# A graph network kernel: one gather in eighty fetched row by row from the sync queue, with small moves around it

**Trace summary.** How to read it: one execution, slowest core, us unless ns; L and a number is a source line. 1 busy time by engine, 2 the same in 40 slices (tenths; PEclk the granted TensorE clock), 3 DMA queues, 4 the chain that set the end, 5 groups by cost and what they waited for, 6 DMA issues and landing times.

```text
span 8421.7 us, 80135 instructions
## 1 busy us (share of the span) xinstructions
PE 5341.6 (63%) x15268; PEld 2661.0 (32%) x15268; DVE 3587.5 (43%) x4606; ACT 1767.1 (21%) x2866; POOL 6235.9 (74%) x6572
## 2 busy tenths in 40 slices
PE   6777777777777777777325555555555555555551
PEld 3333333333333333333212222222222222222220
DVE  5555555555555555555623333333333333333333
ACT  2111111111111111111112222222222222222220
POOL 2777777777777777777777777777777777777776
PEclk9655555555555555555555555555555555555555
DMA  2333333333333333333112222222222222222221
GB/s 75 92 92 92 92 93 92 93 92 93 92 92 92 92 92 92 92 92 93 49 51 79 79 79 79 79 79 80 79 79 79 79 79 79 79 79 79 79 79 50
DMA packets 475777, 695.67 MB, mean 83 GB/s; under 512 B 141072, under 2 KB 142764, under 8 KB 475504
## 3 DMA queue, kind: packets, MB, share of 16 engines
q1 hardware_dynamic: 265390, 480.09, 16.8%
q0 software_dynamic: 209792, 215.25, 12.2%
q10 hardware_dynamic: 578, 0.13, 0.0%
HBM read 373.74 MB, written 321.17 MB: 83 GB/s over the span
## 4 chain that ended last, share of the span: by engine, by line
POOL 62%; issue 26%; DMA 6%; PE 4%; DVE 1%; POOLq 1%; ACT 0%; ACTq 0%; DVEq 0%; SPq 0%
POOL got_sb L382 58%; DMA got_sb<-node_table,idx_sb 5%; PE psum L594 3%; POOL agg_sb L395 1%; POOL agg_sb L410 1%; POOL first_rows L403 1%; PE psum L574 0%; POOLq L191 0%; DVE idx_sb L820 0%; PE psum L563 0%; PE psum L590 0%; DVE msg_sb L837 0%; DMA b2n_row<-in_b2n 0%; POOLq L379 0%; DVE h_sb L751 0%
## 5 line engine op out<-in xcount | busy, mean ns | idle before, releaser
L382 POOL DMA_INDIRECT got_sb<-node_table,idx_sb x6256 | 5904.3, 944 | 2051.4 <-issue 1851.6
L594 PE MATMUL psum<-ident,got_sb 128*128 128x128 f32 x3128 | 870.2, 434 | 2026.0 <-DMA got_sb<-node_table,idx_sb 2026.0
L594 PEld LDWEIGHTS psum<-ident,got_sb 128*128 128x128 f32 x3128 | 559.5, 217 | 2703.1 <-issue 1372.2
L619 PE MATMUL psum<-hid_sb,W2e_sb 128*128 128x512 f32 x782 | 810.9, 1141 | 603.5 <-DVE hid_sb L763 603.5
L950 DVE TENSOR_TENSOR_SCAN first_sb<-psum,first_sb,eT_sb 128x512 f32<-128x512 f32 x390 | 500.1, 1282 | 1040.0 <-ACT eT_sb L522 1040.0
L594 PE MATMUL psum<-ident,run_sb 128*128 128x128 f32 x3128 | 829.1, 420 | 2.1 <-DVE run_sb L969 2.1
L957 DVE TENSOR_TENSOR hid_sb<-first_sb,psum 128x512 f32<-128x512 f32 x391 | 268.7, 687 | 1308.7 <-PE psum L594 1308.7
L615 PE MATMUL psum<-attr_sb,W1e_sb 64*128 64x512 f32 x782 | 808.8, 1136 | 5.0 <-DMA attr_sb<-in_attr_streams 5.0
L717 PE MATMUL psum<-act_sb,W_sb 128*128 128x512 f32 x782 | 748.6, 1061 | 0.1
L467 ACT ACTIVATE rows_sb<-psum 128x512 f32<-128x512 f32 x782 | 459.5, 588 | 1268.4 <-PE psum L594 1268.4
L528 ACT ACTIVATE act_sb<-hid_sb 128x512 f32<-128x512 f32 x391 | 246.0, 629 | 2135.3 <-DVE hid_sb L957 2135.3
(11 more groups left out here) (126 smaller groups left out, 3860.0 us busy)
## 6 DMA issues: line engine op xcount, KB each, us to landing
scan_rows<-rows_sb SPq DMA_DIRECT2D x782, 256.0 KB, 2.1
got_sb<-node_table,idx_sb POOLq DMA_INDIRECT x6256, 2.4
first_rows<-zeros SPq DMA_DIRECT2D x391, 256.0 KB
first_sb<-first_rows SPq DMA_DIRECT2D x391, 256.0 KB, 2.6
attr_sb<-in_attr_streams SPq DMA_DIRECT2D x391, 128.0 KB, 2.6
seg_sb<-same_row SPq DMA_DIRECT2D x1564, 1.0 KB
node_table<-agg_sb SPq DMA_DIRECT2D x10, 560.0 KB
agg_sb<-scan_rows,last_idx POOLq DMA_INDIRECT x200, 2.4
```

The lines of the kernel that those rows point to most:

```text
L382: pool.indirect_dma_start(got_sb[k][:, (2 * j + s) * D:(2 * j + s + 1) * D], None, table, bass.IndirectOffsetOnAxis(ap=idx_sb[k][:, s * J ...
L594: last = pe.transpose(bank[b][:, j * P:(j + 1) * P], rows(j), ident[:, :])
L619: pe.matmul(bank[1][:, :], W2e_sb[:, :], hid_sb[:, :], start=True, stop=True).then_inc(e_mm, 1)
```

**Starting point.**

| what | value |
|---|---|
| time, median of 3 runs | 8436.43 us (8435.91 to 8439.2) |
| the profiled execution, its own time | 8423.74 us |
| its span in the trace | 8421.7 us |
| busy: TensorE / VectorE / ScalarE / GpSimd | 63% / 43% / 21% / 74% |
| GpSimd's share of the chain that ended last | 62%, and 26% "issue" |
| the chain's largest line | the gathers of the two loops, 58% |
| DMA engines, mean busy share in the layer 0 loop | 0.32 |

**Reference program.**

```python
# x: 12500 x 64 nodes; src, dst: 400000 edges, sorted by dst; edge_attr: 400000 x 32
h = maximum(layernorm(x), 0)
x_t = leaky(h @ W1n + b1n) @ W2n + b2n            # node table of layer 0
e_t = leaky(edge_attr @ W1e + b1e) @ W2e + b2e
agg = segment_sum(x_t[src] * e_t * dp_scale, dst, 12500)
x = x + layernorm(h + agg * res_w) * gamma + beta
h = maximum(layernorm(x), 0)
f = concatenate([h[dst], h[src] - h[dst]], -1)    # layer 1
m = relu(f @ W1 + b1) @ W2 + b2
out = segment_max(m, dst, 12500)
x = x + where(isfinite(out), out, 0)
```

**Change tried.**

- In each loop the tiles go in 39 groups of ten, and one tile is left. In the tenth tile of a group GpSimd issues seven gathers in place of eight. The rows of the eighth are fetched by SP: 128 transfers of one row (256 bytes) each, with an address from a register that is loaded from an index table in SBUF, some 14 after each of nine tiles of the group, into a buffer of their own.
- SP issues the two rows of segment marks as one transfer; ScalarE issues the zero fill.
- In the first stage the segment marks are worked out two steps of the loop later and stored ahead of the last part of the table only; the wait for the constants of the node MLP on VectorE comes later.
- In the middle and end stages some small operands of VectorE are copied to PSUM first, the square of the layer norm goes to ScalarE, and one memset for all chunks replaces one in each chunk of the end stage.

```diff
+GT = 10
+ROW_SPLIT = (0, 14, 28, 42, 56, 70, 84, 98, 113, 128)
...
+            def fetch_rows(table, landed, g, part):
+                lo, hi = ROW_SPLIT[part], ROW_SPLIT[part + 1]
+                at = bass.at_runtime_partition(row_idx[0:1, lo:hi], g)
+                _, rows = nc.values_load_multi_w_load_instructions(
+                    at, engines=[mybir.EngineType.SP], min_val=0, max_val=N - 1,
...
+                for n, row in enumerate(rows):
+                    p = lo + n
+                    sp.dma_start(side_sb[p:p + 1, D:2 * D], table[bass.ds(row, 1), :]).then_inc(landed[p // 32], 16)
...
+                with sp.Fori(1, GR - 1) as i:
+                    for q in range(GT):
+                        t, u = i * GT + q, i * (GT // 2) + q // 2
+                        load(t + 2, u + 1, q % 2)
+                        store(t, u, q % 2)
+                        if q < GT - 2:
+                            rows(i, q + 1)
+                        if q == GT - 1:
+                            rows(i + 1, 0)
...
-                for s in range(2):
-                    sp.dma_start(seg_sb[k][s:s + 1, :], same_row[bass.ds(t * SC + s * SEAM, SC)].rearrange("(a n) -> a n", a=1)).then_inc(seg_in[k], 16)
+                sp.dma_start(seg_sb[k][0:2, :], both_streams(t)).then_inc(seg_in[k], 16)
...
             def store(t, u, k):
 
-                sp.dma_start(tile_rows(first_rows, t), zeros[:, :]).then_inc(zeroed, 16)
                 sp.wait_ge(rows_ready, t + 1)
...
                 for j in range(J):
                     for s in range(2):
+                        to = got_sb[k][:, (2 * j + s) * D:(2 * j + s + 1) * D]
+                        if q == GT - 1 and j == J - 1:
+                            if s == 1:
+                                continue
+                            to = side_sb[:, 0:D]
...
+            def zero_fill(t):
+                act.dma_start(tile_rows(first_rows, t), zeros[:, :]).then_inc(zeroed, 16)
...
+            def wait_rows(landed, side, k, g, q):
+                pe.wait_ge(landed[k], got_count(g, q))
+                if q == GT - 1:
+                    for part in side:
+                        pe.wait_ge(part, g * (32 * 16) + 32 * 16)
...
-            dve.wait_ge(node_const_in, 16 * N_NODE_CONSTS)
...
-                    if g == 3 and step >= 2:
-                        prepare(step - 2)
+                    if g == 3 and step >= NCH:
+                        prepare(step - NCH)
...
-                    link(V.tensor_tensor(ag, ag, over_d(coef_plan, c0), ALU.mult))
+                    link(V.tensor_tensor(ag, ag, over_d(mid_coef, c0), ALU.mult))
```

More of the change, by code:

```diff
@@ L29, in stream_sizes, with build @@
     return tiles, tiles * SC
-def build(nc, x, src_streams, dst, attr_streams, W1n, b1n, W2n, b2n, W1e, b1e, W2e, b2e,
+def build(nc, x, src_streams, src_rows, dst, attr_streams, W1n, b1n, W2n, b2n, W1e, b1e, W2e, b2e,
           res_w, dp_scale, gamma, beta, W1, b1, W2, b2, out):
@@ L47, in build @@
     H_LAST = HC - HT * (ST - 1)
+    GR = ST // GT
+    assert GT % 2 == 0 and ST == GR * GT + 1 and GR * P == src_rows.shape[0] * src_rows.shape[1] and len(ROW_SPLIT) == GT
     assert NC * NP == N and 2 * HC <= NC * D and NC % CH == 0 and CH == 5 * GB and HC * P == E
@@ L99, in build @@
             [plan[:, i, :] for i in range(10)]
+        mid = bank[6][0:NP, :]
+        mid_sum, mid_sd, mid_seam = mid[:, 0:CH], mid[:, CH:2 * CH], mid[:, D:2 * D]
+        mid_gamma, mid_beta = mid[:, 2 * D:3 * D], mid[:, 3 * D:4 * D]
+        mid_coef = mid[:, 4 * D:4 * D + NC]
+        end = bank[7][0:NP, :]
+        end_seam, end_low, end_any = end[:, 0:D], end[:, D:D + NC], end[:, D + NC:D + 2 * NC]
         row_sum = sb("row_sum", [P, 1])
@@ L130, in build @@
         scales = sb("scales", [NP, 2])
+        side_sb = sb("side_sb", [P, 2 * D])
+        row_idx = sb("row_idx", [GR, P], I32)
         idx_sb = [sb(f"idx_sb{i}", [P, HT], I32) for i in range(2)]
@@ L160, in build @@
         attr_in, seg_in, got_in, stored = sems("attr_in"), sems("seg_in"), sems("got_in"), sems("stored")
-        zeroed = sem("zeroed")
+        zeroed, row_idx_in = sem("zeroed"), sem("row_idx_in")
+        side_in, side1_in = sems("side_in", 4), sems("side1_in", 4)
         hid_lin = sem("hid_lin")
@@ L167, in build @@
         plan_step, before_mm, before_ready = sem("plan_step"), sem("before_mm"), sem("before_ready")
+        mid_ready, end_ready = sem("mid_ready"), sem("end_ready")
         seam_in, seam1_in = sem("seam_in"), sem("seam1_in")
@@ L194, in supertiles, with groups, got_count @@
             body(ST - 1, ST // 2, 0, True)
+        def groups(eng, body, first=0):
+            for q in range(first, GT):
+                body(q, q // 2, q % 2, 0, q)
+            with eng.Fori(1, GR) as i:
+                for q in range(GT):
+                    body(i * GT + q, i * (GT // 2) + q // 2, q % 2, i, q)
+            body(GR * GT, GR * (GT // 2), 0, GR, 0, True)
+        def got_count(g, q):
+            fewer = 1 if q % 2 else 0
+            per_group = GT // 2 * HT - fewer
+            return g * (per_group * 16) + ((q // 2 + 1) * HT - (1 if q == GT - 1 else 0)) * 16
         def blocks(t, c0, n=CH):
@@ L203, in over_c @@
         def over_c(row, n=CH):
-            return row[:, :].unsqueeze(1).broadcast_to((NP, n, D))
+            return row[0:NP, :].unsqueeze(1).broadcast_to((NP, n, D))
         def edge_order(ps):
@@ L238, in _ @@
             sp.dma_start(idx_all[:, 0:ST * HT], src_streams).then_inc(idx_in, 16)
+            sp.dma_start(row_idx[:, :], src_rows).then_inc(row_idx_in, 16)
             def const(dst_ap, src_ap):
@@ L261, in _ @@
             const(scales[:, 1:2], dp_scale.partition_broadcast(NP))
-            sp.wait_ge(prep_step, 2)
-            sp.dma_start(same_row.rearrange("(p c) -> p c", p=P), same_sb[:, :]).then_inc(same_stored, 16)
             for ch in range(NCH):
+                if ch == NCH - 1:
+                    sp.wait_ge(prep_step, 2)
+                    sp.dma_start(same_row.rearrange("(p c) -> p c", p=P), same_sb[:, :]).then_inc(same_stored, 16)
                 sp.wait_ge(n0_xt, (ch + 1) * GPC)
@@ L269, in _, with both_streams, sp_tiles @@
             sp.wait_ge(same_stored, 16)
-            sp.wait_ge(pool_const, 1)
+            def both_streams(t):
+                ap = same_row[bass.ds(t * SC, SC)]
+                return bass.AP(ap.tensor, ap.offset, [[SEAM, 2], [1, SC]])
+            def fetch_rows(table, landed, g, part):
[3 more added lines that the diff above has]
+                    at, engines=[mybir.EngineType.SP], min_val=0, max_val=N - 1,
+                    skip_runtime_bounds_check_because="the source of an edge is a row of the node table")
+                for n, row in enumerate(rows):
+                    p = lo + n
+                    sp.dma_start(side_sb[p:p + 1, D:2 * D], table[bass.ds(row, 1), :]).then_inc(landed[p // 32], 16)
+            def sp_tiles(load, store, rows):
+                load(0, 0, 0)
+                load(1, 0, 1)
+                rows(0, 0)
+                for q in range(GT):
+                    load(q + 2, q // 2 + 1, q % 2)
+                    store(q, q // 2, q % 2)
+                    if q < GT - 2:
+                        rows(0, q + 1)
+                    if q == GT - 1:
+                        rows(1, 0)
+                with sp.Fori(1, GR - 1) as i:
+                    for q in range(GT):
+                        t, u = i * GT + q, i * (GT // 2) + q // 2
+                        load(t + 2, u + 1, q % 2)
+                        store(t, u, q % 2)
+                        if q < GT - 2:
+                            rows(i, q + 1)
+                        if q == GT - 1:
+                            rows(i + 1, 0)
+                for t in range((GR - 1) * GT, ST):
+                    if t + 2 < ST:
+                        load(t + 2, t // 2 + 1, t % 2)
+                    store(t, t // 2, t % 2)
+                    if t % GT < GT - 2 and t < GR * GT:
+                        rows(GR - 1, t % GT + 1)
             def load(t, u, k):
@@ L288, in store @@
                 sp.dma_start(tile_rows(scan_rows, t), rows_sb[k][:, :]).then_inc(stored[k], 16)
[L290 to L300, removed]
+            sp.wait_ge(row_idx_in, 16)
+            sp.wait_ge(table_stored, 32 * NCH)
+            sp_tiles(load, store, lambda g, part: fetch_rows(node_table, side_in, g, part))
             sp.wait_ge(stored[0], 16 * (ST // 2 + 1))
@@ L316, in load1 @@
                     sp.nop(nofuse=True)
-                for s in range(2):
-                    sp.dma_start(seg_sb[k][s:s + 1, :], same_row[bass.ds(t * SC + s * SEAM, SC)].rearrange("(a n) -> a n", a=1)).then_inc(seg1_in[k], 16)
+                sp.dma_start(seg_sb[k][0:2, :], both_streams(t)).then_inc(seg1_in[k], 16)
                 if since(t, 2):
@@ L327, in store1 @@
                 sp.dma_start(tile_rows(scan_rows1, t), rows_sb[k][:, :]).then_inc(stored1[k], 16)
```

(126 more changed lines are left out.)

**Estimate beforehand.** GpSimd's gathers were taken to bound both loops. Taking 97 us for 78 gathers, 15 us for the middle and end and 15 us for the first stage, 127 us in all, off 8436 gave 8309 us, range 8270 to 8370.

**After the run.** Change in run time: +10.5%.

The changed kernel takes 9325.69 us (median of 4 runs, 9324.3 to 9328.37); the kernel before took 8436.2 us beside it. The ratio is 1.1054, 95% interval 1.1037 to 1.107: slower by 889 us. The profiled execution has a span of 9326.4 us.

The account below looks back on a forecast made before the run.

Parts of the forecast that it names:

- the estimate of SP's work at 60 to 90 us for ten tiles: Both loops: SP's own transfers 12.6 us, 128 rows 47 us, plus unpriced register loading and address arithmetic; 60 to 90 us.
- That fits, with less than a tile's lag behind the store: Both loops: SP's 60 to 90 us fits the group's 98.7 us, SP lagging the store by under a tile.
- the 98.7 us that a group's gathers were reckoned to take: Both loops: time a group of ten tiles takes after the change, with GpSimd's gathers at 1.249 us each.
- The small lag: Both loops: with its added row fetches SP would run less than a tile behind the store.
- 78 gathers fewer, 97 us: Both loops: 39 gathers out of each, at 1.249 us, take 97 us off if SP delivers the rows in time.
- The small moves, 30 us: Outside the loops: about 15 us from the first stage and about 15 us from the middle and end fetches.
- The way to slower that was named: Loops: rows with register load at 0.7 us make ten tiles 107 us, kernel near 8950; chance of any slowdown over 0.2%: 0.21.

**Why the prediction was wrong.**

The prediction said 8309 us, range 8270 to 8370; the kernel took 9325.69 us.

**Main cause.** Ahead of each block of 14 or 15 row fetches SP loads their addresses from SBUF into registers. Such a load took 1.4 to 4.1 us, 2.86 us in the mean, 702 times, and it stands in SP's queue with the block of 5.6 to 6.4 us between a tile's store and a later tile's attribute transfer. With the register loads alone taken out (rows from consecutive addresses, all 9984 transfers kept) the kernel took 8366.2 us, 0.9936 of the kernel before beside it, where the changed kernel took 1.1054: about 940 us. With all row fetches taken off SP and the rest of the change kept it took 8385.88 us.

**The step that failed** is the estimate of SP's work at 60 to 90 us for ten tiles, and what was concluded from it: "That fits, with less than a tile's lag behind the store". It didn't fit. Ten tiles took 114.7 us in the layer 0 loop and 108.9 us in the layer 1 loop; SP's waits for rows to store were 13.0 and 8.6 us of that, so SP's own work (all but those waits) was 101.7 and 100.3 us, against the 98.7 us that a group's gathers were reckoned to take. The register loads, which had no price in the sum, are 2005 / 78 = 25.7 us of this; 128 rows at 0.41 us, forecast at 0.37, are 52 us, and the issues of the other transfers were put at 12.6 us. The last 10 us or so lie between the transfers: semaphores, the arithmetic of addresses and, once in a group where the loop begins anew, 2.5 us. Without the register loads SP's own work was 74.8 and 72.7 us, and GpSimd set the pace.

**The small lag failed too, by the order of SP's queue.** SP issues in the order of its program, and the loads run only two tiles ahead. With the block ahead of the attributes, the store, a slow register load, the rows, the attribute transfer and TensorE's, VectorE's and ScalarE's work up to a later store form one loop of 22.6 us for two tiles, against 20.0 us of gathers. With the attribute loads put ahead of the block, and nothing else changed, the kernel took 8869.17 us, 1.0534 of the kernel before, so about 440 us of the loss come from the order; a part of them from register loads that took 2.46 us in this order. There SP's own work was 98.9 and 95.5 us for ten tiles, and they still took 108.3 and 103.6 us. Nine of ten tiles have a block and keep SP busy for some 10.4 us each, over the 9.99 us of a tile's gathers; at the tenth, which has none, SP waits for rows to store. That wait didn't go when the fetched rows were left unread, so that nothing waited for their buffer (8894.22 us), so it isn't the buffer's handover. That it is TensorE's chain behind loads that came late is read from the trace and wasn't isolated by a run.

The Trainium skill, "Runtime: NRT & Kernel Launch", section "Instruction fetch mechanics", puts a register load at about 200 ns a register; the loads that the page describes are from HBM. For 14 registers that would be an estimate of 2.8 us. The loads here are from SBUF. The trace agrees in the mean only, 2.86 us: single loads lie around 1.8 and 3.6 us and none between 2.1 and 3.3 us, and why is open.

**78 gathers fewer, 97 us: mis-sized.** Without the register loads, where GpSimd set the pace again, the change brought 20 us more than with all gathers on GpSimd, not 97. A gather with its idle time took 1.261 us beside the row fetches and 1.248 us without them, 80 us in sum. That the 9984 transfers or their instructions cause this is what the runs leave; which of the two isn't shown. Leaving the rows unread didn't change it (8365.19 us); in that kernel 57 of the 80 us lie in 48 pauses of GpSimd, 0.9 to 2.3 us each and some 160 us apart, for which the trace names nothing waited for. With all gathers on GpSimd there was no such pause.

**The small moves, 30 us: near.** With all row fetches off SP they brought 35 us together. The first stage was forecast at 15 us, and its node table came 11.4 us earlier; the fetches of the middle and end were forecast at 15 us and got 17 and 4.5 us shorter. No move was tried singly, so why the fetches got shorter isn't shown.

**The way to slower that was named** was a row at 0.7 us with its load, and 8950 us. The rows with their loads cost (78 / 128) 0.61 us each, less than that, and still the kernel ended later: that sum had some 18 us for all else in ten tiles, where SP spent 22 to 24 us and then waited another 13.0 and 8.6 us.

**What to carry to other kernels.**

Before a busy engine's work goes to an idle queue, price all that the queue will spend on it, the loading of registers and the gaps between transfers too; the rows of the kernel before can't show them. Then look at what will stand behind the new work. A sum just under the period wasn't enough here: with the attribute loads first SP's own work for ten tiles was 98.9 and 95.5 us, and ten tiles took 108.3 and 103.6 us, as single tiles were over 9.99 us and the slack of the tenth wasn't used. Follow the loop from a store through the inserted block, the next load's landing and the engines back to the next store, and hold it against the period. Put the loads that others wait for ahead of long blocks.

**What the runs showed of the hardware that had not been expected.**

- A load of 14 or 15 registers from SBUF on SP took 1.36 to 4.07 us (median 3.45 us), while a one-row transfer with its register arithmetic took 0.41 us. With the attribute loads first, the loads took less (2.46 us in the mean) and again fell in two clusters, around 1.4 and 3.2 us. In the changed kernel the cluster goes by the block's place in its group: the loads of the first, third, fifth and seventh of the nine blocks took 1.36 to 2.10 us, the other five 3.35 to 4.07 us.
- Small transfers from SP's queue aren't free for GpSimd: its indirect DMAs went from 944 to 947 ns, and its time between them grew, together by 80 us over 6178 gathers, most of it in single pauses of 0.9 to 2.3 us.
